# Second biases of a mixture of experts, added from broadcast rows on VectorE instead of as products on TensorE

## The edit

The rows `b2[e]` of all experts are loaded to every partition (a tile of 8 x 256 numbers, 8 KB on each partition, 1 MB in all), by one DMA on SyncE's queue at the start of the node stage. Ahead of each expert's adds VectorE runs seven further instructions `x = b2[e] * comb[:, e] + x`, both tensors in SBUF. TensorE's `turn_combine` and `biases`, ScalarE's `copy_combine` and VectorE's `add_projected(c)` ahead of expert 0 are gone. A wait for VectorE's own earlier bank reads now stands once ahead of the seven instructions (`s_vr, ring.n`), and one for the seven behind them; the wait at each pair (`ring.n - 4`) is gone.

```
@@ load_node_inputs @@
-        (f.b2[0:NE, :], w["L0_ffn_b2"]),
@@ node_stage @@
-    combT, at = cut(m.big, at, CN)
+    b2, at = cut(m.big, at, NE, D)
...
-    LOADS = 16 * (4 + 13 + NE + 2 + 4)
+    LOADS = 16 * (4 + 12 + NE + 2 + 4)
@@ sync @@
+            put(sp.dma_start(b2, w["L0_ffn_b2"].unsqueeze(0).to_broadcast([P, NE, D])), s["bias_rows_loaded"])
             load_x(1)
             load_x(2)
@@ vector @@
             def add_expert(c, e):
                 x = x_of(c)
+                add_bias(c, e)
+                st.wait()
                 for j in range(4):
                     bank = filled()
-                    dve.wait_ge(s_vr, ring.n - 4)
                     for b in pairs(j):
                         ins = v.scalar_tensor_tensor(out=x[:, b, :], in0=bank[:, (b % 2) * D:(b % 2 + 1) * D],
                                                      scalar=comb[:, c % 2, b, e:e + 1], in1=x[:, b, :], op0=ALU.mult, op1=ALU.add)
                     ins.then_inc(s_vr, 1)
+
+            def add_bias(c, e):
+                x = x_of(c)
+                if c == 0 and e == 0:
+                    dve.wait_ge(s["bias_rows_loaded"], 16)
+                dve.wait_ge(s_vr, ring.n)
+                for b in range(CB):
+                    st.add(v.scalar_tensor_tensor(out=x[:, b, :], in0=b2[:, e], scalar=comb[:, c % 2, b, e:e + 1],
+                                                  in1=x[:, b, :], op0=ALU.mult, op1=ALU.add))
...
-                add_projected(c)
                 add_expert(c, 0)
@@ tensor @@
-            def turn_combine(c):
...
-            def biases(combined):
...
             ready = hidden(0, 0)
-            combined = turn_combine(0)
...
                 coming = hidden(c, 1)
-                biases(combined)
                 expert(c, 0, ready)
...
-                if after:
-                    combined = turn_combine(c + 1)
                 expert(c, 7, ready)
@@ scalar @@
-            def copy_combine():
...
             gap(0)
-            copy_combine()
...
                     gelu(0)
-                    copy_combine()
```

More of the change, by code:

```diff
@@ L966, in node_inputs @@
     f.bkv, at = cut(m.big, at, 2 * D)
-    f.b2, at = cut(m.big, at, D)
     f.nodes, at = cut(m.big, at, 2, NB)
@@ L975, in node_inputs @@
     return f
-NODE_WORDS = 2 * 2 * NE * D + 6 * D + D + 4 * NE + 6 * D + 3 * D + 2 * NB + CB * D
+NODE_WORDS = 2 * 2 * NE * D + 6 * D + D + 4 * NE + 6 * D + 2 * D + 2 * NB + CB * D
 def load_node_inputs(act, f, w):
@@ L1018, in node_stage @@
     w1, w2, wqkv, wsum, b1, router = f.w1, f.w2, f.wqkv, f.wsum, f.b1, f.router
-    rowc, bkv, b2, nodes = f.rowc, f.bkv, f.b2, f.nodes
+    rowc, bkv, nodes = f.rowc, f.bkv, f.nodes
     late_x, at = cut(m.big, 0, 2, CB, D)
@@ L1048, in node_stage @@
     names = ("node_setup_steps", "node_steps", "affine_ready", "sigmoids_ready",
-             "sums_masked", "tokens_ready", "late_tokens_ready", "gap_ready", "gap_exp", "combine_ready", "x1_ready",
+             "sums_masked", "tokens_ready", "late_tokens_ready", "gap_ready", "gap_exp", "combine_ready", "x1_ready", "bias_rows_loaded",
              "kv_ready", "kv_stored", "q_scattered",
@@ L1417, in logits @@
                 mm.then_inc(s_vf, 1)
[L1419 to L1435, removed]
             def hidden(c, e):
@@ L1558, in copy_sums @@
                 a(sgT[:, 512:CN], filled()[:, 0:CN - 512], ACT.Copy).then_inc(s_ar, 1)
-            def copy_combine():
-                a(combT[0:NE, 0:512], filled()[0:NE, :], ACT.Copy).then_inc(s_ar, 1)
-                a(combT[0:NE, 512:CN], filled()[0:NE, 0:CN - 512], ACT.Copy).then_inc(s_ar, 1)
             def sigmoids(c):
```

## The program it belongs to

```
probs = softmax(logits);  rw, re = top_k(probs, 2);  rw = rw / rw.sum(-1)
combine = zeros((N, E)).at[arange(N)[:, None], re].set(rw)
out = tokens
for e in range(E):
    h = gelu(tokens @ w1[e] + b1[e], approximate=False)
    y = h @ w2[e] + b2[e]
    out = out + combine[:, e:e + 1] * y
```

## The kernel as it stood

| | us |
|---|---|
| median of 3 runs | 5948.36 |
| lowest and highest | 5946.02, 5952.58 |
| the profiled execution's own time | 5954.48 |
| its span, first to last instruction | 5952.7 |
| node stage in it, about | 2202 to 3225 |

### Profiler output for the unedited kernel

How to read it: one execution, slowest core, us unless ns; L and a number is a source line. 1 busy time by engine, 2 the same in 40 slices (tenths; PEclk the granted TensorE clock), 3 DMA queues, 4 the chain that set the end, 5 groups by cost and what they waited for, 6 DMA issues and landing times. The chain is left out here.

```text
span 5952.7 us, 40357 instructions
## 1 busy us (share of the span) xinstructions
PE 2832.9 (48%) x10552; PEld 1752.9 (29%) x10552; DVE 4609.5 (77%) x9300; ACT 949.1 (16%) x2658; POOL 3597.6 (60%) x3664
## 2 busy tenths in 40 slices
PE   0312332540001008999996444444444444445798
PEld 0212222430001005666664111211111111113565
DVE  7988888779989845566653899999898999987433
ACT  0111111111111113222221111111111111111222
POOL 3777777777777774232202777777777777775000
PEclk9999999999955558999998677776777677777899
DMA  3444444433333331121103888888888888885000
GB/s 86 159 148 151 145 148 155 139 122 105 105 101 105 106 110 42 41 88 60 59 31 106 255 265 261 268 261 266 262 264 265 260 267 261 266 262 160 23 19 19
DMA packets 343617, 924.97 MB, mean 155 GB/s; under 512 B 86388, under 2 KB 126021, under 8 KB 343258
## 3 DMA queue, kind: packets, MB, share of 16 engines
q0 software_dynamic: 201712, 588.31, 33.1%
q1 hardware_dynamic: 98042, 175.20, 8.4%
q10 hardware_dynamic: 43632, 158.88, 6.9%
HBM read 662.53 MB, written 259.59 MB: 155 GB/s over the span
## 5 line engine op out<-in xcount | busy, mean ns | idle before, releaser
L1701 POOL DMA_INDIRECT big<-keys_values,idx x1712 | 1623.0, 948 | 521.7 <-issue 521.7
L592 POOL DMA_INDIRECT big<-in_edge_attr,big x1568 | 1590.9, 1015 | 567.1 <-issue 459.9
L1919 PE MATMUL bank<-big,ident 128*128 128x512 f32 x1712 | 998.1, 748 | 1155.5 <-DVE big L1806 1155.5
L1919 PEld LDWEIGHTS bank<-big,ident 128*128 128x128 f32 x1712 | 407.7, 246 | 1745.4 <-issue 1712.5
L832 DVE SCALAR_TENSOR_TENSOR bank<-bank,big 128x128 f32<-128x128 f32 x1565 | 560.9, 358 | 255.0 <-DMA big<-in_edge_attr,big 205.6
L1796 DVE TENSOR_TENSOR big<-big,bank 128x1024 f32<-128x1024 f32 x428 | 511.7, 1217 | 196.1 <-DMA big<-keys_values,idx 196.1
L904 ACT ACTIVATE big<-bank 128x512 f32<-128x512 f32 x392 | 234.2, 597 | 1851.0 <-DVE bank L832 1834.2
L301 PE MATMUL bank<-ident,big 128*128 128x128 f32 x210 | 51.8, 426 | 996.4 <-DVE big L241 996.4
L1801 DVE TENSOR_REDUCE big<-big 128x32 f32<-128x1024 f32 x428 | 519.2, 1213 | 0.0
L857 PE MATMUL bank<-big 128*128 128x50 bf16 x3200 | 354.9, 278 | 321.0 <-DVE big L646 321.0
L1806 DVE TENSOR_TENSOR big<-big,bank 128x1024 f32<-128x1024 f32 x428 | 500.2, 1212 | 0.0
(11 more groups left out here) (361 smaller groups left out, 4163.8 us busy)
## 6 DMA issues: line engine op xcount, KB each, us to landing
running_sums<-big ACTq DMA_DIRECT2D x196, 512.0 KB, 2.8
running_attention<-big SPq DMA_DIRECT2D x107, 544.0 KB, 4.4
queries_by_row<-big ACTq DMA_DIRECT2D x107, 512.0 KB
big<-queries_by_row SPq DMA_DIRECT2D x107, 512.0 KB, 6.1
big<-keys_values,idx POOLq DMA_INDIRECT x1712, 3.8
big<-in_edge_attr,big POOLq DMA_INDIRECT x1568
keys_values<-big SPq DMA_DIRECT2D x7, 1792.0 KB, 7.4
x_after_layer<-big SPq DMA_DIRECT2D x7, 896.0 KB, 5.8
```

Source lines behind the costliest of these rows:

```text
L592: pool.indirect_dma_start(out=z.rows[:, r, k, :], out_offset=None, in_=w["edge_attr_128"][:, :], in_offset=bass.IndirectOffsetOnAxis(ap=z. ...
L1701: pool.indirect_dma_start(out=kv[:, r, k, :], out_offset=None, in_=t["kv"][:, :], in_offset=bass.IndirectOffsetOnAxis(ap=m.idx2[:, c:c + 1 ...
L1919: mm = pe.matmul(bank[2 * (b % 2) + i // 2][:, :], lhsT=m.ident[:, :], rhs=kv[:, b % RINGK, i * S + j:(i + 1) * S + j + 1:S, D:KW], start= ...
```

## A guess before measuring

TensorE sets the node stage's pace, with room on VectorE. 3 x 4.8 + 2 x 6.5 + 5.0 + 4.6 - 3.7 - 0.4 = 32.9 us, so median 5948.4 becomes 5915.4; range 5904 to 5932.

## On the chip

Faster: a run takes 0.56% less time than it did.

| | before | after |
|---|---|---|
| median, us (5 runs each) | 5948.36 | 5918.85 |
| lowest and highest | 5946.02, 5952.58 | 5910.97, 5923.44 |
| the profiled execution's own time | 5954.48 | 5910.97 |
| its span | 5952.7 | 5909.2 |

The ratio is 0.9944, with a 95% interval of 0.9933 to 0.9955: the kernel became faster by 0.56%, 33 us. The medians of these five runs lie 29.5 us apart. The forecast was 5915.4 and 33 us.

What follows compares the result with a forecast made beforehand.

Steps and rivals of the forecast that it cites:

- What is removed.: On TensorE: the turn of the weights, 0.77 us six times, and 14 bias products, 4.96 us in chunk 4.
- T: Start of `hidden(c, 1)` on TensorE; from there to `hidden(c, 2)` 17.11 us in chunk 4 should become 12.15.
- The price of a fall, 1.67: TensorE's granted clock drops to 0.50; behind `turn_late` one such drop was put at 1.67 us.
- the 4.96 us for the products: TensorE in chunk 4: 3.46 us of bias products plus the last 1.5 in expert 0 at low clock.
- What is added.: On VectorE: seven adds per expert, 2.95 us a burst, 23.6 a chunk, mostly falling into waits and priced at nothing.
- rivals 3 and 4: VectorE waits one GpSimd instruction per burst (5927, chance 0.05); or they take turns at the port (5964, chance 0.04).
- The path to `turn_late`.: At expert 0: `turn_late` starts at T + 20.8 instead of T + 25.6, after a wait of 2.5 us.
- Chunk 0 loses 3.7: First chunk gains nothing: the burst delays GpSimd's gather by 2 us, and TensorE's idling costs one clock fall, 1.7.
- I leave these as they are: Clock falls behind `turn_late`, 1.67 us each, paid by chunks 1, 4 and 5, were assumed unchanged.
- Rivals 1 and 2: Low clock stays, falling at another thin place (gain 19.4, 5929, chance 0.17); or goes altogether (41.8, 5906.6, chance 0.12).
- rival 2: Low clock goes altogether on TensorE and the gather is not held up: gain 41.8 us, 5906.6, chance 0.12.

Runs made afterwards that it cites:

- before_2: The kernel before, unchanged, run for a second profile; one execution took 5952.19 us.
- No_bursts: The changed kernel without the bias adds on VectorE, second biases left out; median 5919.41 us, ratio 0.9937 to the kernel before.
- early_rows: Changed kernel with two VectorE moves around expert 0, plus GpSimd's gather of chunk 1's degree rows ahead of the sums' gather; 5893.61 us, ratio 0.9901.
- dense_products: The kernel before with products of 128 rows in place of the 8-row bias products, second biases left out; 5944.04 us, ratio 0.9974.

## Looking back

### Why the prediction was right, point by point

The time, 5918.85, lies 3.5 us from the forecast, and the ratio's 33 us is the forecast sum. Point by point:

- *What is removed.* T to `hidden(c, 2)`: 12.06, forecast 12.15. The price of a fall, 1.67, held: 1.5 to 1.7 in the profiles of the changed kernel. Of the 4.96 us for the products, 3.4 are the products (15.47 - 12.06, the chunks of before_2 without a fall) and the rest the clock.
- *What is added.* Bursts of 2.85, also beside a running gather; all 56 took 2.82 to 2.92. VectorE never waited for GpSimd in a burst; rivals 3 and 4 are out. Pricing the bursts at nothing was right; that TensorE's expert 0, and not the burst, is what holds `last_norm` back was in the sum (T + 12.9) but was not named as the reason. No_bursts shows it.
- *The path to `turn_late`.* T + 20.54, forecast T + 20.8; a wait of 2.31, forecast 2.5.
- *Chunk 0 loses 3.7: mis-sized.* GpSimd lost 0.6 us to the burst, not 2. From the first gather instruction to chunk 1's T it is 142.8, 142.1 and 144.6 us before and 141.5, 142.8 and 141.6 after: a gain of 1.2 where the sum had a loss of 2.9 (the 3.7 less one turn of the weights). That chunk 0 saves almost nothing because it waits for the gather was right, and early_rows shows the cause. The fall that was forecast there came: from `turn_sums(1)` to `hidden(0, 3)` it is 8.7 us in this profile, 2316.28 against 2307.55. But `mask_sums(1)` starts 47.3 us behind the first gather instruction (2302.14 - 2254.81), where it had started 48.1 behind it, so the delay that the sum charged did not arrive there.
- *"I leave these as they are": mis-sized.* The falls at the other two places were held constant. Counted over chunks 1 to 5 before `turn_late` and 0 to 5 behind the logits, the three profiles of before have 8, 6 and 8, those of after 5, 4 and 5. With the falls behind the products (8, 5 and 6, counting a long one as two) some 9 falls a run are gone, 15 us, where the sum had 8 of them, 13.6 us. Why there are fewer at the other places I did not test. The profile of dense_products has 4 of them, with the transposes and as many products left on TensorE, so the lower number does not need the move of the work.

As a check of the parts: 6 x 3.4 for the products, 4.6 for the turns and 15 for the clock give 40 us, against 39 in the profiles. Rivals 1 and 2 were the two directions of this term, and by the profiles the truth lies between the forecast and rival 2. The single pair of profiles shown at the top, 43.5 us apart, overstates the gain: the profiled execution before lay 6.1 us above its median, the one after 7.9 below.

So the mechanism was right, and that the sum meets the ratio to the microsecond is luck. The sum was made from the first profile of the kernel before, and for that pair it gave 32.9 us where the stages differ by 42.3 (968.4 - 926.1); the two mis-sized terms make most of the difference. The ratio's interval alone leaves 27 to 40 us, and why the means of the profiles say 39 and the timed runs 33 stays open.

### What to carry to other kernels

Count the waits that added work can fill: here a burst of 2.85 us an expert took the place of 3.0 us of waiting for banks and cost nothing, while a second one at six of eight experts cost 55 us in all. Look for TensorE stretches of a few us that do little (few rows, few columns, or a wait), since each can cost 1.7 us or more again behind it; spread thin products between full products. When an early phase shows no gain, look for what else it waits for: moving 14 gathers forward gave 10 us.

### What the runs showed of the hardware that I had not expected

- 14 products of 8 rows in 3.4 us cost a fall of the clock in 15 of 18 chunks (1 to 6, three profiles); 14 of 128 rows, with other values, in the same place did in none of six. The fall cost 1.7 us, sometimes 3.3. The Trainium skill ("TensorE: Matmul & The Clock Gate", section "What's actually happening") says that the throttled clock is the default and activity releases it. The trace agrees, and adds that an engine shown busy without a gap can still lose the clock: the trace shows no idle time between the products of few rows.
- The same stretch of program falls in one execution and not in the next, so that the length of the node stage of one unchanged kernel differed by 7.5 us between three profiles.
- A VectorE burst with two SBUF inputs started at 2284.21 in the middle of a gather instruction (2283.80, 0.95 us), and neither was slowed: the burst took 2.83. The two gather instructions behind took 1.21 and 1.28, where the earlier trace rows had shown 6.82 beside a longer series. The rule of the Trainium skill ("SBUF — State Buffer", section "Who interferes with whom") that was quoted ahead says that the one that issues second blocks fully. The longer GpSimd instructions agree in kind. No run here shows VectorE waiting behind GpSimd: by that rule this burst would have waited until 2284.75 if the gather instruction held the port to its end, and it did not.
